# Routing between two layers: the first four tiles' addresses ahead of the other four tiles' statistics, and two attention scores moved forward

**Profile.** How to read it: one execution, slowest core, us unless ns; L and a number is a source line. 1 busy time by engine, 2 the same in 40 slices (tenths; PEclk the granted TensorE clock), 3 DMA queues, 4 the chain that set the end, 5 groups by cost and what they waited for, 6 DMA issues and landing times.

```text
span 451.2 us, 9021 instructions
## 1 busy us (share of the span) xinstructions
PE 408.4 (91%) x2012; PEld 285.2 (63%) x2015; DVE 253.1 (56%) x674; ACT 151.4 (34%) x322; POOL 176.8 (39%) x184
## 2 busy tenths in 40 slices
PE   0999999899789899799769999999999999999694
PEld 0544444348575455358667887878877877787473
DVE  4998999999988689231013333344233423343356
ACT  1695031121144663212213433433443334343001
POOL 8980000028312067777603435352535333535100
PEclk9999999999888999899969999999999999999999
DMA  7999999682020012222245998999689967943994
GB/s 258 344 330 309 342 410 409 200 253 92 1 65 0 1 59 104 96 99 87 71 126 173 281 300 242 281 331 298 221 264 316 296 188 255 291 129 117 409 410 146
DMA packets 49663, 97.07 MB, mean 215 GB/s; under 512 B 6765, under 2 KB 24933, under 8 KB 49633
## 3 DMA queue, kind: packets, MB, share of 16 engines
q1 hardware_dynamic: 43632, 85.17, 58.2%
q0 software_dynamic: 5856, 11.54, 7.3%
q10 hardware_dynamic: 144, 0.01, 0.0%
HBM read 60.95 MB, written 39.93 MB: 224 GB/s over the span
## 4 chain that ended last, share of the span: by engine, by line
PE 50%; DVE 21%; POOL 10%; issue 7%; DMA 6%; ACT 3%; SPq 1%; POOLq 1%; DVEq 0%
PE ps L955 21%; POOL slots L556 9%; PE ps L979 6%; PE ps L768 5%; PE ps L983 4%; PE ps L865 4%; DMA R<-parts 4%; PE ps L780 3%; DVE A L1171 3%; DVE ring L1094 2%; PE ps L988 2%; DVE ring L1089 2%; PE ps L823 1%; DVE H L1048 1%; DVE W L1094 1%
## 5 line engine op out<-in xcount | busy, mean ns | idle before, releaser
L571 POOL DMA_INDIRECT parts<-H,target x73 | 70.2, 962 | 117.2 <-issue 63.6
L955 PE MATMUL ps<-A,ring 128*112 128x128 f32 (+3 forms) x768 | 103.9, 293 | 1.4 <-issue 1.3
L955 PEld LDWEIGHTS ps<-A,ring 128*112 128x112 f32 (+1 forms) x768 | 96.3, 184 | 13.0 <-issue 12.9
L1365 DVE TENSOR_TENSOR H<-ps,L 64x128 f32<-64x128 f32 (+1 forms) x64 | 19.8, 309 | 108.1 <-ACT L L722 105.1
L556 POOL DMA_INDIRECT slots<-R,addr_u x48 | 48.8, 1017 | 32.4 <-ACT R L686 18.1
L733 ACT ACTIVATE H<-ps,weight 128x256 f32<-128x256 f32 (+1 forms) x79 | 33.4, 469 | 57.8 <-PE ps L983 39.6
L722 ACT ACTIVATE L<-ps 112x256 f32<-112x256 f32 (+1 forms) x64 | 26.2, 409 | 48.3 <-PE ps L955 46.8
L792 PE MATMUL ps<-xT,W 128*128 128x512 f32 (+1 forms) x88 | 39.0, 597 | 2.8 <-DVE H L1048 1.6
L540 POOL TENSOR_TENSOR A<-A 128x512 f32<-128x512 f32 x4 | 10.8, 2698 | 66.9 <-DVE A L1138 66.9
L979 PE MATMUL ps<-ring,L 112*128 112x256 f32 x128 | 34.9, 394 | 1.0 <-issue 0.7
L792 PEld LDWEIGHTS ps<-xT,W 128*128 128x128 f32 (+1 forms) x88 | 16.1, 187 | 25.3 <-issue 23.8
(11 more groups left out here) (172 smaller groups left out, 598.6 us busy)
## 6 DMA issues: line engine op xcount, KB each, us to landing
ring<-in_wgu SPq DMA_DIRECT2D x32, 704.0 KB, 4.7
slots<-zeros SPq DMA_DIRECT2D x1, 12384.0 KB, 48.8
A<-slots SPq DMA_DIRECT2D x64, 129.0 KB, 3.1
ring<-in_wda SPq DMA_DIRECT2D x32, 224.0 KB, 4.8
parts<-zeros SPq DMA_DIRECT2D x1, 6144.0 KB, 62.4
R<-parts SPq DMA_DIRECT2D x8, 768.0 KB, 12.6
late<-zeros SPq DMA_DIRECT2D x1, 4096.0 KB, 36.9
ring<-in_wdc SPq DMA_DIRECT2D x32, 128.0 KB, 5.0
```

Of the source, the lines that this page charges most:

```text
L571: pool.indirect_dma_start(out=out, in_=ye[0:m, u, e, j], out_offset=bass.IndirectOffsetOnAxis(ap=target[0:m, u, e, j:j + 1], axis=0), in_o ...
L955: mm = pe.matmul(out, rgu[u][:, e, c, lo:lo + m], xeT[:, b, e, c, 0:n], start=c == 0, stop=c == DC - 1)
```

**Old kernel.**

| what | value |
|---|---|
| time, median of 3 runs | 451.42 us (450.69 to 453.79) |
| the profiled execution's own time | 453.45 us |
| its span, first to last instruction | 451.2 us |
| TensorE (PE) busy | 408.4 us, 91% |
| VectorE (DVE) busy | 253.1 us, 56% |
| GpSimd (POOL) busy | 176.8 us, 39% |
| ScalarE (ACT) busy | 151.4 us, 34% |
| mean granted TensorE clock | 0.976 |
| chain that ended last, by engine | PE 50%, DVE 21%, POOL 10%, issue 7%, DMA 6%, ACT 3% |
| share of that chain on the scatters, L556 | 9% |

**Reference program.**

```python
x = x + s * g                                   # end of layer 0
xn = _layernorm(x, axis=-1)
s = _L1_attn_ref(xn, Wq, Wk, Wv, Wo)
# _L1_attn_ref: q, k, v = xn @ Wq, xn @ Wk, xn @ Wv
#   scores = q^T k / sqrt(8) per batch; softmax; (weights, v^T) -> @ Wo
g = _silu(_L1_ffn_ref(xn, ...))
x = x + s * g

# _L1_ffn_ref: 64 experts, top 6 of each token, at most 192 slots per expert
scores = softmax(x @ gate_w.T)
topk_w, topk_idx = top_k(scores, 6)
topk_w = topk_w / (topk_w.sum(-1) + 1e-20)
pos = running number of the token within its expert; valid = pos < C
buf[expert, pos] = x[token]
eo = (silu(buf @ w_gate) * (buf @ w_up)) @ w_down
y[token] += eo[expert, pos] * weight
return y + shared_swiglu(x)
```

**Patch.** On VectorE, `fill_rows(0)` and `address(0)` come ahead of `moments` and `normalise` of the second part. On ScalarE, the second part's root comes behind the takes of both v products of part 0, where it stood ahead of them. On TensorE, the first part's positions come ahead of the third q/k product, where they stood ahead of the fifth; scores 0 and 1 come between part 0's v products and part 1's transposes, logits and q/k products, and the second part's positions come ahead of score 2. Scores 0 and 1 use PSUM banks 2 and 3, and the second part's transposes use banks 0 and 1.

```diff
-        JOBS = ([(kind, i) for hf in range(NH) for kind, i in [("qk", hf * TH + t) for t in range(TH)]
-                 + [("v", c * NH + hf) for c in range(DC)]] + [("score", b) for b in range(B)]
-                + [("vmix", b) for b in range(B)] + [("mixed", b) for b in range(B)] + [("shared", b) for b in range(B)])
+        qkv1 = [[("qk", hf * TH + t) for t in range(TH)] + [("v", c * NH + hf) for c in range(DC)] for hf in range(NH)]
+        scores_of = [[("score", hf * (B // NH) + b) for b in range(B // NH)] for hf in range(NH)]
+        mixes = [("vmix", b) for b in range(B)] + [("mixed", b) for b in range(B)] + [("shared", b) for b in range(B)]
+        JOBS = qkv1[0] + scores_of[0] + qkv1[1] + scores_of[1] + mixes
         BY_DVE = ("vmix",)
-        EARLY = TH + DC
-        POSITIONS_BEFORE = {("qk", TH): 0, ("score", 0): 1}
-
-        ROOT_BEFORE = ("v", 0)
+        TAKEN = [job for job in qkv1[0] + qkv1[1] + scores_of[0] + scores_of[1] + mixes if job[0] not in BY_DVE]
+        MIXED = [job for job in JOBS if job[0] in BY_DVE]
+        EARLY = JOBS.index(("vmix", 0))
+        POSITIONS_BEFORE = {("qk", 2): 0, ("score", B // NH): 1}
 
         def bank_of(j):
 
+            if JOBS[j] in scores_of[0]:
+                return 2 + j % 2
             return j % 2 if j < EARLY else j % 4
...
         @block.scalar
...
-                act.copy(xT[:, 1, half[hf]], ps[:, 2 * hf + 1]).then_inc(s_xTb, 1)
-                act.copy(xT[:, 0, half[hf]], ps[:, 2 * hf]).then_inc(s_xTa, 1)
+                act.copy(xT[:, 1, half[hf]], ps[:, 1]).then_inc(s_xTb, 1)
+                act.copy(xT[:, 0, half[hf]], ps[:, 0]).then_inc(s_xTa, 1)
...
-            for j, (kind, n) in enumerate(JOBS):
-                if (kind, n) == ROOT_BEFORE:
+            for kind, n in TAKEN:
+                j = JOBS.index((kind, n))
+                if (kind, n) == ("qk", TH):
                     root(1)
-                if j == EARLY:
                     take_xT1(1)
                     exponents(1)
...
         @block.tensor
...
                 if (kind, n) in POSITIONS_BEFORE:
                     positions(POSITIONS_BEFORE[kind, n])
-                if j == EARLY:
-                    transposes(lambda t: rows[:, t, 0], s_xn1, range(TH, NT))
+                if (kind, n) == ("qk", TH):
+                    pe.wait_ge(s_fa, taken(qkv1[0][-1]))
+                    transposes(lambda t: rows[:, t, 0], s_xn1, range(TH, NT), banks=(0, 0))
                     logits(1)
...
                 elif kind == "score":
                     if n == 0:
-                        pe.wait_ge(s_fa, NT + DC * NH)
+                        pe.wait_ge(s_sg0, NT // 2)
+                    if n % (B // NH) == 0:
+                        pe.wait_ge(s_fa, taken(qkv1[n * NH // B][-1]))
...
         @block.vector
...
             gated(2)
             gated(3)
             locate(0)
+            fill_rows(0)
+            address(0)
             moments(x1_ready, tiles_of[1])
-            fill_rows(0)
             normalise(3, tiles_of[1], row_of, s_xn1)
-            address(0)
             subtract_peak(1)
             choose(1)
             locate(1)
             fill_rows(1)
             address(1)
```

More of the change, by code:

```diff
@@ L311, in program, with taken @@
         TH = NT // NH
-        JOBS = ([(kind, i) for hf in range(NH) for kind, i in [("qk", hf * TH + t) for t in range(TH)]
-                 + [("v", c * NH + hf) for c in range(DC)]] + [("score", b) for b in range(B)]
-                + [("vmix", b) for b in range(B)] + [("mixed", b) for b in range(B)] + [("shared", b) for b in range(B)])
+        qkv1 = [[("qk", hf * TH + t) for t in range(TH)] + [("v", c * NH + hf) for c in range(DC)] for hf in range(NH)]
+        scores_of = [[("score", hf * (B // NH) + b) for b in range(B // NH)] for hf in range(NH)]
+        mixes = [("vmix", b) for b in range(B)] + [("mixed", b) for b in range(B)] + [("shared", b) for b in range(B)]
+        JOBS = qkv1[0] + scores_of[0] + qkv1[1] + scores_of[1] + mixes
         BY_DVE = ("vmix",)
-        EARLY = TH + DC
-        POSITIONS_BEFORE = {("qk", TH): 0, ("score", 0): 1}
-        ROOT_BEFORE = ("v", 0)
+        TAKEN = [job for job in qkv1[0] + qkv1[1] + scores_of[0] + scores_of[1] + mixes if job[0] not in BY_DVE]
+        MIXED = [job for job in JOBS if job[0] in BY_DVE]
+        EARLY = JOBS.index(("vmix", 0))
+        POSITIONS_BEFORE = {("qk", 2): 0, ("score", B // NH): 1}
         def bank_of(j):
+            if JOBS[j] in scores_of[0]:
+                return 2 + j % 2
             return j % 2 if j < EARLY else j % 4
+        def taken(job):
+            return (MIXED if job[0] in BY_DVE else TAKEN).index(job) + 1
         def bank_free(eng, j):
@@ L329, in bank_free @@
             if earlier:
-                by_dve = JOBS[earlier[-1]][0] in BY_DVE
-                n = sum((kind in BY_DVE) == by_dve for kind, _ in JOBS[:earlier[-1] + 1])
-                eng.wait_ge(s_fd if by_dve else s_fa, n)
+                job = JOBS[earlier[-1]]
+                eng.wait_ge(s_fd if job[0] in BY_DVE else s_fa, taken(job))
         GU1 = [(f, hf) for f in range(FST) for hf in range(NH)]
@@ L748, in _, with transposes @@
         def _(pe):
-            def transposes(xn, ready, tiles):
+            def transposes(xn, ready, tiles, banks=(0, 2)):
                 for t in tiles:
@@ L752, in transposes @@
                     for c in range(DC):
-                        mm = pe.transpose(ps[:, 2 * (t // TH) + c, (t % TH) * P:(t % TH + 1) * P],
+                        mm = pe.transpose(ps[:, banks[t // TH] + c, (t % TH) * P:(t % TH + 1) * P],
                                           xn(t)[:, c * P:(c + 1) * P], ident[:])
@@ L930, in _ @@
                 mm.then_inc(s_job, 1)
-            pe.wait_ge(s_fa, sum(kind not in BY_DVE for kind, _ in JOBS[:-2]))
+            pe.wait_ge(s_fa, len(TAKEN) - 2)
             pe.wait_ge(s_sizes, 1)
@@ L937, in _ @@
                 transpose_slots(0, e, 1, full[e])
-            pe.wait_ge(s_fa, sum(kind not in BY_DVE for kind, _ in JOBS))
+            pe.wait_ge(s_fa, len(TAKEN))
             pe.wait_ge(s_hz, 1)
@@ L1294, in _ @@
             dve.memset(xe[REST:, :, :, 1], 0.0).then_inc(s_xz, 1)
-            first_score = JOBS.index(("score", 0))
             for n in range(B):
-                j = first_score + n
+                j = JOBS.index(("score", n))
                 dve.wait_ge(s_job, j + 1)
@@ L1302, in _ @@
             for n in range(B):
-                dve.wait_ge(s_fa, first_score + n + 1)
+                dve.wait_ge(s_fa, taken(("score", n)))
                 link(dve.reciprocal(asum[:, n], asum[:, n]))
```

**Outcome.** The edit saved 1.2% of the run time.

| | before | changed |
|---|---|---|
| median of the first timed runs | 451.1 us (450.69 to 453.79, 4 runs) | 445.54 us (443.1 to 448.64, 4 runs) |
| the traced execution's own time | 453.45 us | 447.31 us |
| its span | 451.2 us | 445.6 us |

The ratio is 0.9878 with a 95% interval of 0.9828 to 0.9927; ten more runs on another occasion gave 0.9888 (0.9842 to 0.9935). Of the before's 451.25 us that is 5.0 us, clearly faster, where 1.8 us had been forecast.

The account below looks back on a forecast made before the run. The stage before the expert loop ends with the later of GpSimd's scatters plus reload or TensorE's queue. Slots at 228.56 us, less the delayed queue's end at 226.8, gave 1.8 us gained: 449.6 us, between 447.0 and 452.2.

Parts of the forecast that it names:

- The main cause of the gain: Ahead of the expert loop: earlier scatters end TensorE's wait for the slots, worth at most 5.86 us by themselves.
- The step that failed: Start of the expert loop: gain taken as 228.56 - 226.8 = 1.8 us, with no term for work behind the wait.
- the stand of 5.86 us: TensorE's wait from its last product at 222.71 us until the slots land at 228.56 us.
- 4.1 us by which TensorE's queue was to end later: TensorE's products ahead of the expert loop: queue ends near 226.8 us instead of 222.7.
- The size of the slip: Second half's positions come about 4.1 us later: two scores 3.6 us, ScalarE's take of the last v product 0.5 us.
- the time of the two scores: 3.6 us on TensorE, coming back only ahead of the gate/up product's 2.43 us wait, where it is worth nothing.
- Early addresses: VectorE begins addresses at about 144.7 us instead of 151.49, so scatters and reload end 6.8 us earlier.
- The range: Whole kernel: between 447.0 and 452.2 us, around 449.6 us.
- the chance of 0.08 for over 1%: Whole kernel faster by over 1%, needing a second-half slip below 1.4 us: chance 0.08.

**Why the prediction was wrong.**

**The main cause of the gain was forecast, its size was not.** TensorE used to stand 5.86 us ahead of the expert loop, waiting for the slots, which GpSimd had finished scattering too late. In the changed kernel the slots are there when TensorE's last product ends: the stand is gone, and the loop's first products run at full clock. One added wait that let only GpSimd's scatters start later (25.2 instead of 19.2 us after the first layer's last output products), with all other work in the changed order, brought a stand of 4.62 us and the half clock behind it back and took the gain away: 450.3 us, a ratio to the kernel before of 0.9985 (0.9946 to 1.0025), against 0.9888 (0.9842 to 0.9935) without it. So the gain hangs on the slots' arrival. The wait put them some 1.2 us later than the order of before does at equal clock, so not quite all that it took is the gain.

**The step that failed: the work behind the stand was put at nothing.** The sum counted the stand of 5.86 us, less 4.1 us by which TensorE's queue was to end later, and came to 1.8 us. It had no term for what the stand does to the work behind it. In the kernel before, the loop's first 24 products ran behind the stand at 1.2 GHz and took 5.40 us; in the changed kernel they take 3.52 us at 2.4 GHz. That is 1.9 us, and 1.8 + 1.9 = 3.7 us of the 5.0 us measured. The row at half clock stood in the trace of the kernel before, right behind the row of the stand, and could have been read. The Trainium skill ("TensorE: Matmul & The Clock Gate", Part 1) describes it as a gate that is closed by default and that activity opens; the traces agree, with 0.81 granted between 222 and 240 us before and 1.00 after.

**A second size: the 5.86 us came from a trace with half clock in it.** Its queue had lost 1.7 us in the gate/up products (15.70 instead of 14.00 us), which shortened the stand. Counted from the start of the first layer's last output products, and with all ahead of the stand at full clock, the queue of before ends after 84.9 us and the slots are there after 92.3 us: a stand of 7.4 us. (This is from a trace of the order of before with those output products at full clock, less 1.7 us of half clock in its q/k products.) The changed queue ends after 88.9 us, 4.0 us later, in the trace with GpSimd's added wait, where all of it ran at full clock. By these figures the change is worth 7.4 - 4.0 + 1.9 = 5.3 us at full clock, close to the 5.0 us measured. This is an estimate from single traces, and that it comes so near is partly luck: in all three traced executions of the changed kernel, which are of its slower group, half clock ahead of the loop took 3.4 to 6.2 us back (the queue ended after 92.3, 92.3 and 95.1 us), and what the average over many runs is hangs on how often that happens.

**What the clock behind the stand costs over many runs is not shown.** Useless products put into the stand of the kernel before, which leave the slots' arrival alone, made it 2.5 us faster (0.9944, 0.9904 to 0.9984), but in the one execution traced the loop still began at half clock, 5.18 us. With two more products the 24 took 3.43 us in the trace, but the time fell by only 0.9 us, not clear of noise (0.9979, 0.9949 to 1.0009).

**The size of the slip held, by luck, as its reason did not.** The prediction said that the transposes of the second four tiles (part 1), and all that follows them, would come 4.1 us later because two scores, and ScalarE's taking a product out of PSUM, stood ahead of them. With the first layer's last output products, which run just ahead of this stage, at full clock in both, the transposes start 14.6 us after those products in the order of before and 18.7 us after them in the changed order: 4.1 us. But with the early addresses alone, and no score ahead, it was 18.6 us. What holds the transposes up is VectorE, which works on part 1's statistics and rows only once the addresses are done; the scores fill TensorE's stand there, which without them is 4.24 us. They may not be free of use: with the early addresses alone, the q/k products behind that stand took 8.65 us instead of 7.1, and the ratio was 0.9968 (0.9939 to 0.9997) against 0.9888 for the whole change. The medians of ten runs lie closer, 449.51 and 448.26 us; the difference is that four of the changed kernel's ten took 443 us. That the stand is what keeps the kernel from such runs is not shown, as traces of the whole change without it had q/k products of 8.07 to 9.72 us.

**The new order of products does gain by itself.** The prediction said that the time of the two scores comes back only ahead of the wait for the shared expert's results, where it is worth nothing. At full clock it does come back there: waits of 1.91 and 3.67 us in place of the one of 2.4 us. But worth nothing it is not. The new order alone gave 447.2 us (0.9938, 0.9896 to 0.9981), 2.8 us, although the slots came as late as before: it moved part of the stand from ahead of the loop to the middle of the queue, and in its trace the first 24 products took 3.52 us behind a stand of 0.54 us. That this stand was so short is in part chance, since the products behind the 3.67 us had lost 2.7 us at half clock. The early addresses alone gave 1.4 us, both together 5.0 us. The interval of the whole change overlaps that of the new order alone, and its median of ten, 448.26 us, is not below 447.2, so what the early addresses add to the new order is not settled by these two alone; the added wait above is what speaks for them.

**Early addresses: forecast 6.8 us, in the traces 7.5 us.** Counted from the start of the same output products (part 1's), the last scatter went from 89.1 to 81.6 us. Some of that is not the change's: in the trace of before, those output products ran at half clock, 6.65 us against 3.72. In a trace of the order of before with them at full clock, the first scatter came 24.0 us behind them, in the changed kernel 19.2 us, so at equal clock it is 4.8 us. Once the slots are early enough, TensorE's queue sets the start of the loop and more earliness brings nothing. There is little to spare, though: a last scatter 81.6 us behind the output products, and 6.3 us from there to the slots' transposes as in the traces with a stand, make 87.9 us (an estimate), against 88.9 us for the queue at full clock.

**The range was too narrow, and the chance of 0.08 for over 1% far too small.** Both kernels have two groups of runs. The changed one took 443.0 to 443.8 us in 6 of 15 runs, at a mean granted clock of 0.990 to 0.995, and 447.3 to 450.2 us in the other 9, at 0.973 to 0.980. The traces of the longer ones show half clock between 154 and 195 us, behind short waits, in other amounts each time (part 1's q/k products took 8.07, 8.27 and 9.72 us), and a loop that is always the same. The kernel before never had a mean clock above 0.982 in 50 runs. The Trainium skill says in the same Part 1 that the gate's monitor runs free of the kernel, so that one kernel meets it in another phase each time. The traces agree so far that the same waits were followed by full clock in one execution and by half clock in another; why there should be just two groups, it does not say. Which runs fall into which group no run here controlled. The output products ahead of the stage, too, were at half clock in both traces of the kernel before (6.65 and 6.46 us) and at full clock in all three of the changed one; if that is not chance, some of the gain lies there, and this stays open.

**What to carry to other kernels.**

Price a stand of TensorE together with the stretch behind it: look at the granted clock after the wait, and compare the first products there with the same line later on. Products that stand ready for later are worth trying where the engine waits anyway, even if nothing ends earlier for it by the dependencies: here that alone made the kernel 2.8 us faster. Compare many runs of each kernel, and look at how they are spread beside the median. Before a sum is taken from one trace, check which of its rows ran at half clock, as they may not be there in the next run of either kernel.

**What the runs showed of the hardware that was not expected.**

- Behind stands of 4.62, 5.72 and 5.86 us the loop's first 24 products took 5.67, 5.38 and 5.40 us; without a stand, or behind one of 0.54 us, they took 3.52 us. A short wait was no guarantee: with useless products in the stand and waits of 0.61 and 1.46 us left, they took 5.18 us.
- The same wait has different effects in different runs. Behind waits of 1.91 and 3.67 us the 32 gate/up products ran at full clock in one execution (14.00 us) and not in two others (16.82 and 16.73 us).
- The runs of the changed kernel lie at 443 to 444 us or 447 to 450 us with nothing between; in the traces of the longer ones the half clock lies ahead of the loop, and the estimate with that stretch at full clock gives the shorter time.
